# Softmax exponential taken per head from the score banks, with the negated maximum as bias, in a three-layer decoder kernel

**Profile.** The page is one execution under the profiler, slowest core; times in us unless marked ns, Lnnn a source line. Parts: engine busy times, 40 slices in busy tenths (PEclk is TensorE's granted clock), DMA queues, the critical chain, the costliest instruction groups (busy, mean ns, idle before and its releaser), DMA issues.

```text
span 598.8 us, 8701 instructions
## 1 busy us (share of the span) xinstructions
PE 553.5 (92%) x3096; PEld 445.3 (74%) x3096; DVE 384.8 (64%) x910; ACT 244.4 (41%) x445; POOL 106.1 (18%) x272
## 2 busy tenths in 40 slices
PE   5999999999999999789989999999999999999954
PEld 4888485767667586568779888887888879778733
DVE  3565656473747456654665777857778577787733
ACT  3586343517152434342524344523444234444401
POOL 6021120202021120012211120301302113040210
PEclk9999999999999999799999999999999999999977
DMA  8916000000000000352100001000000000000000
GB/s 259 329 50 245 2 1 1 0 1 1 1 0 2 0 1 1 110 164 45 36 1 1 1 2 53 1 1 19 1 18 2 1 19 1 19 3 19 0 19 18
DMA packets 15309, 21.64 MB, mean 36 GB/s; under 512 B 4952, under 2 KB 5464, under 8 KB 15264
## 3 DMA queue, kind: packets, MB, share of 16 engines
q1 hardware_dynamic: 15104, 21.06, 10.6%
q0 software_dynamic: 160, 0.01, 0.1%
HBM read 18.96 MB, written 2.10 MB: 35 GB/s over the span
## 4 chain that ended last, share of the span: by engine, by line
PE 73%; DVE 17%; ACT 4%; issue 4%; DMA 2%; POOL 1%; DVEq 0%; SPq 0%; POOLq 0%; ACTq 0%
PE ps L554 13%; PE ps L556 12%; PE ps L555 12%; PE ps L643 11%; PE ps L805 6%; PE ps L781 5%; PE ps L568 4%; PE ps L791 3%; DVE smax L1299 2%; DVE stage L1308 2%; DMA stage<-in_L_attn_w_gate 2%; PE ps L636 2%; PE ps L753 1%; ACT work L968 1%; PE ps L770 1%
## 5 line engine op out<-in xcount | busy, mean ns | idle before, releaser
L554 PE MATMUL ps<-wsplit,xsplit 128*128 128x512 f32 (+1 forms) x288 | 117.6, 408 | 4.3 <-DVE xsplit L1516 4.3
L556 PE MATMUL ps<-wsplit,xsplit 128*128 128x512 f32 (+1 forms) x288 | 109.9, 382 | 0.0
L555 PE MATMUL ps<-wsplit,xsplit 128*128 128x512 f32 (+1 forms) x288 | 109.8, 381 | 0.0
L1037 ACT ACTIVATE stage<-stage 128x512 f32<-128x512 f32 x64 | 40.4, 631 | 121.2 <-DVE stage L1308 121.0
L643 PE MATMUL ps<-wdT,work 128*128 128x512 f32 (+1 forms) x176 | 80.4, 603 | 0.1
L554 PEld LDWEIGHTS ps<-wsplit,xsplit 128*128 128x128 f32 x288 | 55.2, 191 | 16.4 <-DVE xsplit L1516 6.0
L781 PE MATMUL ps<-wdT 128*128 128x256 f32 x256 | 66.7, 383 | 0.4 <-POOL wdT L500 0.4
L555 PEld LDWEIGHTS ps<-wsplit,xsplit 128*128 128x128 f32 x288 | 55.2, 192 | 10.1 <-issue 1.4
L556 PEld LDWEIGHTS ps<-wsplit,xsplit 128*128 128x128 f32 x288 | 54.9, 191 | 9.9
L968 ACT ACTIVATE work<-ps 128x512 f32<-128x512 f32 (+1 forms) x96 | 50.5, 541 | 25.6 <-PE ps L636 16.0
L643 PEld LDWEIGHTS ps<-wdT,work 128*128 128x128 f32 (+1 forms) x176 | 32.5, 193 | 35.3 <-issue 33.5
(11 more groups left out here) (162 smaller groups left out, 937.1 us busy)
## 6 DMA issues: line engine op xcount, KB each, us to landing
stage<-in_L_attn_w_gate SPq DMA_DIRECT2D x2, 1024.0 KB, 5.5
work<-in_L_attn_w_up SPq DMA_DIRECT2D x2, 1024.0 KB, 14.2
stage<-in_L_attn_w_down SPq DMA_DIRECT2D x2, 1024.0 KB, 13.6
work<-in_ctx SPq DMA_DIRECT2D x8, 256.0 KB, 2.9
out<-work SPq DMA_DIRECT2D x8, 256.0 KB, 2.0
stage<-in_L_xattn_Wk SPq DMA_DIRECT2D x1, 1024.0 KB, 5.5
stage<-in_L_xattn_Wv SPq DMA_DIRECT2D x1, 1024.0 KB
xs<-in_x SPq DMA_DIRECT2D x1, 1024.0 KB, 5.3
```

The source lines that it names most:

```text
L554: mm(dst, a[1], b[0], start=first, stop=False)
L555: mm(dst, a[0], b[1], start=False, stop=False)
L556: return mm(dst, a[0], b[0], start=False, stop=last)
L1037: nc.scalar.activation(pr[g % 2], sub[g % 2], ACT.Exp).then_inc(sm["exp_done"], 1)
```

**Timings so far.**

| | before |
|---|---|
| median of 3 runs | 599.35 us (599.22 to 599.86) |
| the profiled execution: time, span | 600.5 us, 598.8 us |
| busy over the whole span: TensorE, VectorE, ScalarE, GpSimd | 553.5 (92%), 384.8 (64%), 244.4 (41%), 106.1 us (18%) |
| shares of the chain of waits: TensorE, VectorE, ScalarE | 73%, 17%, 4% |
| granted TensorE clock, mean | 0.981 |

**Reference program.**

```python
def _L0_xattn_ref(q, k, v, Wq, bq, Wk, bk, Wv, bv, interference, amp, Wo, bo):
    ...
    qh, kh, vh = (interfere(qh), interfere(kh), interfere(vh))
    scores = jnp.einsum('bhqdm,bhkdm->bhqkm', qh, kh) / math.sqrt(dk)
    weights = jax.nn.softmax(scores, axis=3)
    out = jnp.einsum('bhqkm,bhkdm->bhqdm', weights, vh)
    out = jnp.transpose(out, (0, 2, 1, 3, 4)).reshape(b, s, dm)
    return out @ Wo.T + bo
x = _layernorm(x + _L0_attn_ref(...), axis=-1)
x = _layernorm(x + _L0_xattn_ref(x, ctx, ctx, ...), axis=-1)
x = _layernorm(x + _L0_ffn_ref(x, ...), axis=-1)
```

**Change tried.** The subtraction on VectorE and its SBUF tile are gone. VectorE's reduction writes the negated maxima. ScalarE waits for the maxima and makes eight passes of 128 x 64 per group, each reading its part of the score bank in PSUM with one column of the negated maxima as bias. TensorE's scores of group n and VectorE's maxima of group n wait for the exponential of group n-2.

```diff
-        sub = [st_flat[:, n * D:(n + 1) * D] for n in range(2)]
...
                 if n >= 2:
-                    pe.wait_ge(sm["sub_done"], n - 1)
+                    pe.wait_ge(sm["exp_done"], n - 1)
                 for mp in range(2):
...
             def exps(u, g):
                 n = 8 * u + g
-                act.wait_ge(sm["sub_done"], n + 1)
+                act.wait_ge(sm["max_done"], n + 1)
                 if n >= 2:
                     act.wait_ge(sm["ptr_mm"], n - 1)
-                nc.scalar.activation(pr[g % 2], sub[g % 2], ACT.Exp).then_inc(sm["exp_done"], 1)
+                for r in range(8):
+                    heads = slice(r * S, r * S + S)
+                    ins = nc.scalar.activation(pr[g % 2][:, heads], score_ps[g % 2][:, heads], ACT.Exp,
+                                               bias=smax[:, g % 2, r:r + 1])
+                ins.then_inc(sm["exp_done"], 1)
...
                 dve.wait_ge(sm["score_mm"], n + 1)
                 if n >= 2:
-                    dve.wait_ge(sm["sub_done"], n - 1)
-                sc = score_ps[g % 2].rearrange("p (r k) -> p r k", k=S)
-                V.tensor_reduce(smax[:, g % 2, :], sc, AX.X, ALU.max).then_inc(sm["max_done"], 1)
-
-            def less_max(u, g):
-                n = 8 * u + g
-                dve.wait_ge(sm["max_done"], n + 1)
-                if n >= 2:
                     dve.wait_ge(sm["exp_done"], n - 1)
                 sc = score_ps[g % 2].rearrange("p (r k) -> p r k", k=S)
-                mb = smax[:, g % 2, :].rearrange("p (r a) -> p r a", a=1).to_broadcast([P, 8, S])
-                V.tensor_tensor(sub[g % 2].rearrange("p (r k) -> p r k", k=S), sc, mb,
-                                ALU.subtract).then_inc(sm["sub_done"], 1)
+                V.tensor_reduce(smax[:, g % 2, :], sc, AX.X, ALU.max, negate=True).then_inc(sm["max_done"], 1)
...
                         row_max(u, g)
-                        less_max(u, g)
```

More of the change, by code:

```diff
@@ L211, in decoder_kernel @@
             x2Tf_done ar_mm base_mm rmax_done rexp_done hw_done max_done rden_done router_step hwT_mm hwT_done
-            lora_mm y3_done v3_done r3_done x3_done score_mm sub_done exp_done ptr_mm pT_done av_mm av_done
+            lora_mm y3_done v3_done r3_done x3_done score_mm exp_done ptr_mm pT_done av_mm av_done
             dve_step act_step pool_step vx_zero tneg_set counted
```

**Outcome.** The edit cost 1.6% of the run time.

The changed kernel is slower by 1.6%: median 609.76 us (606.67 to 610.63, 4 runs) against 599.61 us (599.22 to 599.93, 4 runs) before, ratio 1.0158, 95% interval 1.013 to 1.0186.

A forecast was written before the change was run, and what follows sets the result against it. It took TensorE's queue as the attention loop's bound, VectorE and ScalarE close behind. Path delays of +8 us, less about 3 us from VectorE's relief, gave +5 us: 604.5 us, range 596 to 612.

The forecast's parts named there:

- The cost of a pass: ScalarE's exponential: one 64-column pass about 0.30 us, one every 0.20 us, so eight take 1.7 us a group.
- the way to a faster kernel: Short exponential passes follow every 0.125 us, about 1.1 us a group, path 0.2 shorter; near 594 us, chance of faster 0.24.
- The path from the maxima to the turn 0.35 us longer, and no longer hidden: Attention groups without extra work: path about 2.5 us; 0.35 in some three groups of each of eight tiles, +8 us.
- At the router the relief is lost and 0.35 us added: Last group of a tile, ahead of the router's small steps: ScalarE's order cancels the subtraction's gain, and 0.35 us is added.
- VectorE's relief, 3 us given back: Without the subtraction VectorE loses 44 us of work; about 3 us return where its queue is late for other reasons.
- 68 us more work: ScalarE gains about 68 us of work over 64 groups and stays under full load; no term in the sum.

**Why the prediction was right in direction, and too small by half.**

The prediction had 604.5 us, 596 to 612, slower; measured are 609.8 us, ratio 1.0158 (1.013 to 1.0186). The time lies in the range, and the loss is about twice the one forecast (5 us). The range is wide enough to hold it, though one term of the sum was too small, a part of it came to nothing, and one loss was left out.

The main cause: the exponential of a group takes ScalarE 1.75 us in eight passes of 64 columns, 1.1 us more than the 0.63 of the one pass before. With one pass per group and all else of the change kept, the kernel took 588.6 us, below the 599.9 of before in the same comparison (ratio 0.981); with four passes 593.7; with eight 609.8. The split alone, on the kernel before with its subtraction kept, made it 614.7 (609.6 to 615.9; some 3 us of it, by an estimate from its trace, a lower granted clock). The change as a whole thus has two parts of opposite sign: dropping the subtraction is worth some 11 us where one pass is made, and the seven extra passes then cost some 21.

Point by point:

- **The cost of a pass: right.** The prediction worked out 0.30 us for one and 0.20 from one to the next, 1.7 us a group; measured are 0.34 (median; the shortest 0.31) and 0.20, 1.75 us. It took them from an exponential of 8 columns with a pointer as bias and from the spacing of four 256-column passes in a row that had a pointer too. Two 256-column copies without a pointer would have suggested 0.125 a pass, and that was the way to a faster kernel that the prediction put at 594 us. It did not come. The Trainium skill, "ScalarE: Activation LUTs", section "What ACT_TABLE_LOAD costs", has about 280 ns + 0.833 ns a column for an ACTIVATE with a pointer as bias and 186 ns + 0.833 ns without. For 64 columns that gives estimates of 333 and 239 ns, and the traces agree: medians of 341 and, in the kernel that reads the subtracted tile without a pointer, 240. It also says that neighbours overlap by about 93 ns; without the pointer the traces agree (240 ns long, 0.15 us apart), with it the measured overlap is more, 0.14 us (0.34 - 0.20), and there the measurement decides.

- **The path from the maxima to the turn 0.35 us longer, and no longer hidden: right in kind, too small.** This is the main step. The prediction had this in some three groups of each of eight tiles, 24 times 0.35, 8 us. TensorE waited for the exponential ahead of the turn 19 times and 12.2 us in all, before 5 times and 3.4: +8.8 us, in fewer groups than forecast, with 0.64 us a wait. In the changed kernel one such stretch reads: maxima end at 464.07, eight passes to 465.85, turn at 465.90 after 0.88 us of idle, where the kernel before had 0.48.

- **At the router the relief is lost and 0.35 us added: half wrong.** The prediction gave the router's small steps on VectorE, in the last group of a tile, no gain from the dropped subtraction and 0.35 us of loss, because ScalarE's exponential for them comes no earlier. VectorE did wait for it, 3.9 us against 0.3, but it comes to those steps without having subtracted first. From the start of the last group's scores to VectorE's last step ahead of the router's product it took 6.31 us before and, in most tiles in turns, 6.56 and 6.05 after; TensorE's wait for the product is 5.0 us in both. Against the kernel before, the term is zero. It is the sum of two: with one pass a group this wait was 3.5 us, so that dropping the subtraction gave 1.5 us and the eight passes took them back. That the gain goes was right, the 0.35 on top of it was not.

- **VectorE's relief, 3 us given back: right in size, not in place.** With an equally long, unused operation put back on VectorE the changed kernel took 612.9 us, ratio 1.0225 against 1.0158, some 4 us more (2.9 by the loops of the two profiled executions). The prediction had the 3 us where VectorE's queue is late for other reasons than the router. The largest difference with the load back is at the router, where TensorE's wait was 7.0 us and not 5.0, so the size came out in part by luck.

- **What the sum left out: ScalarE's queue.** The prediction noted 68 us more work and that ScalarE stays under full load, and gave this no price. With one pass per group and two unused copies a group instead, so that ScalarE is as busy as in the changed kernel (311 and 314 us), the kernel took 602.8 us and not 588.6 (ratios to the kernel before 1.0072 and 0.981). So here an engine that was busy for half of the time (52% of the span) still handed its later results over late, as its queue runs in order. In the changed kernel one such place shows, beside the turn: the split input of the attention's output projection, which ScalarE starts and VectorE ends.

```profile
DVE xsplit L1508 <- ACT xsplit L967: 5.7, 5, 1.5
...
PE ps L553 <- DVE xsplit L1508: 7.0, 6, 2.6
```

VectorE's wait for ScalarE's half was 1.4 us before and is 5.7, TensorE's wait behind it was 4.3 and is 7.0: 2.7 us that no term of the sum had.

The sum as measured in the two profiled executions, then: 8.8 us ahead of the turn, 2.7 ahead of the output projection, 0 at the router, some 1.5 us less in the rest, +10.0 us in the loop (from the attention's first scores to the end). These already hold what VectorE's relief gave back (3 to 4 us), so that the gross loss through ScalarE is some 13 to 14 us, where the prediction had 8.

How much of the seven passes' cost is queue and how much is path isn't settled: the unused copies cost 12 us of the loop against 20 for the passes, but they also hold back an exponential here and there, so the two shares don't simply add. The profiled executions do show where the loss falls, and it differs. Against one pass a group and no copies, the eight passes lengthen TensorE's wait ahead of the turn by 11.7 us and those ahead of the output projection and the router's product by 2.6 and 1.5; the copies lengthen them by 1.9, 4.5 and 3.1.

**What to carry to other kernels.**

In this kernel folding the subtraction into the activation's bias paid with one pass per group (588.6 us against 599.9), still paid with four (593.7) and cost with eight (609.8). One bias column per head turns one instruction into eight, and at 64 columns 0.15 us of each 0.20 us step is not columns (64 x 0.8 ns = 0.05; passes of 128 and 512 columns took 377 and 688 ns, 0.8 ns a column). Price such a split from the spacing of short instructions of the same kind (here with a pointer operand), and then price the engine's extra occupancy too: look at what stands behind the new work in the same in-order queue and who waits for that. Since a softmax row may be shifted by any constant, one shift for all heads of the row keeps the gain (588.6 us here) where the scores' range allows it: with another head's maximum, scores that differ widely between heads could overflow.

**What the runs showed of the hardware that was not expected.**

- Eight short passes come further apart from PSUM with a pointer as bias than from SBUF without one. Eight passes of 64 columns take 1.75 us from PSUM with the pointer (0.20 apart) and 1.28 from SBUF without it ((1.28 - 0.24) / 7 = 0.15 apart). Source and pointer were changed together, so which of them does it wasn't told apart.
- The first layer, which none of these kernels touches, ended at two times: the first scores of the attention start at 290.9 to 291.5 us in five of the seven profiled executions and at 288.0 and 288.3 in the other two. In all seven TensorE idled for 3.48 us near 243 us, and within 0.5 us of the end of that its granted clock fell to the lower of its two levels (1.2 and 2.4 GHz), for 6.8 us in the five and for 3.4 us in the two; the mean granted clock from 235 to 255 us is 0.83 in the five and 0.91 in the two. Why the stretch was shorter in the two was not looked into. The difference of 3 us is as much as some of the effects above, and it is why the loops are compared here beside the whole times.
